# A linear-attention and windowed-attention block on one core: prologue rewritten, last layer norm moved per batch into the second gated stage

### Which function is being tuned?

```python
xn = layernorm(x)                                  # prologue: per token over 128 channels
qkv = xn @ Wqkv + bqkv                             # 16 heads of 8
q = q / max(norm(q over a head's 8 channels), 1e-12)   # the same for k: 64 norms per token pair
feat = exp(clip(q @ omega * sqrt(2 s) - s, -20, 20)) * sqrt(weight / 32)   # 2 x 32 features a head
ctx = causal_linear_attention(feat_q, feat_k, v)
x1 = x + layernorm(ctx @ Wout + bout)
xc = layernorm(x1)
for l in range(2):
    xc = xc + windowed_attention(shift(xc)) @ wo   # stage B
    h = layernorm(shift(xc)) @ w1 + b1             # stage C
    xc = xc + (h_a * gelu(h_g)) @ w2 + b2
result = x1 + layernorm(xc)                        # the end
```

### Which lines change?

Loads get semaphores of their own, in a new order, and the padding buffers are set by VectorE before the first load is in. The inverse norms of batch 0 come from ScalarE's square root with a Newton step on VectorE; batches 1 to 7 keep GpSimd's power. The layer norm of x, its transposes and its copies go batch by batch: batches 0 to 2 in the prologue, batch 3's statistics too, and the others inside stage A's loop. Six products of zeros are put on TensorE in the prologue. The masks and the tables move to the end of stage A. In layer 2 the hardware loops of VectorE and GpSimd in stage C are written out, and the last layer norm goes batch by batch between their steps; its stores are eight instead of four.

```diff
 # GpSimd
+            G.memset(a_vz[:], 0.0).then_inc(a_zeroed, 1)
...
+            x_rstds(0)
+            pool.wait_ge(root_in, 1)
+            G.tensor_tensor(quad_t[:, 4], quad_t[:, 3], power[:, 1:2].broadcast_to([P, A_R]),
+                            ALU.pow).then_inc(root_ready, 1)
+            for b in range(1, FRONT):
+                x_rstds(b)
+            a_head_norms(1)
             for g in range(BATCH + 2):
                 if g >= 2:
                     a_rstds(0, g - 2)
+                if FRONT <= g + 3 < BATCH:
+                    x_rstds(g + 3)
                 if g + 2 < BATCH:
                     a_head_norms(g + 2)
                 if g >= 2:
                     a_rstds(1, g - 2)
+                if g == BATCH - 2:
+                    pool.wait_ge(const_loaded, CONST_LOADS * 16)
+                if BATCH - 2 <= g < BATCH - 2 + DEPTH:
+                    tables(g - (BATCH - 2))
...
+                    for b in range(BATCH - 3):
+                        c_front(b)
+                        if b >= 2:
+                            f_root(b - 2)
+                        if b >= 4:
+                            f_added(b - 4)
+            for b in range(BATCH - 5, BATCH):
+                f_root(b)
+                f_added(b - 2)
+            for b in range(BATCH - 2, BATCH):
+                f_added(b)
 # ScalarE
+            act.wait_ge(zeros_ready, 1)
+            nc.scalar.activation(a_none[:], zeros[:, 0:1], ACT.Sqrt)
+            x_turned_out(0)
+            x_turned_out(1)
+            a_squares(0)
+            act.wait_ge(a_ss_ready, 1)
+            nc.scalar.activation(a_root[:, 0], a_ss[:, 0], ACT.Sqrt).then_inc(root_sb, 1)
             act.wait_ge(feat_bias_ready, 1)
             nc.scalar.activation(feat_ends[:], quad_t[:, 7], ACT.Exp).then_inc(feat_ends_exp, 1)
             a_qkT_out(0)
+            a_squares(1)
+            x_turned_out(2)
 # VectorE
+            V.memset(zeros[:], 0.0).then_inc(zeros_ready, 1)
+            for pad in (c_w1[:, :, HID:HCH * P], c_w2[:, HCH - 1], c_b1[:], hT[:, :, 0:1], b_kT[:, :, 1::UPS, :]):
+                V.memset(pad, 0.0).then_inc(zeroed, 1)
...
             def a_step(g): # for j in range(4)
                     if j == 0 and 2 <= g < BATCH + 2:
                         a_projected(g - 2)
+                    if j == 0 and FRONT <= g + 3 < BATCH:
+                        x_stats(g + 3)
-                    if j == 1 and g + 1 < BATCH:
+                    if j == turn_at(g) and g + 1 < BATCH:     # 2 for g == 0, else 1
                         a_normalised(g + 1)
...
+                    if j == 2 and g + 3 < BATCH:
+                        x_normalised(g + 3)
+                    if j == 1 and g == BATCH:
+                        masks_set()
...
+            def a_norms_inverted():
+                dve.wait_ge(root_sb, 1)
+                n, y, r, ss = a_root[:, 1], a_root[:, 2], a_root[:, 3], a_ss[:, 0]
+                then(V.tensor_scalar(n, a_root[:, 0], 1e-12, None, ALU.max))
+                then(V.reciprocal(y, n))
+                then(mult(r, ss, y))
+                then(V.scalar_tensor_tensor(out=n, in0=r, scalar=-0.5, in1=y, op0=ALU.mult, op1=ALU.mult))
+                then(V.scalar_tensor_tensor(out=r, in0=n, scalar=1.5, in1=y, op0=ALU.add, op1=ALU.mult))
+                then(V.tensor_scalar(a_rn[:, 0], r, 1e12, None, ALU.min))
...
+                    for b in range(BATCH):
+                        c_step(m1 + b, b, min(3, BATCH - 1 - b))
+                        if b >= 1:
+                            f_stats(b - 1)
+                        if b >= 3:
+                            f_normalised(b - 3)
+            f_stats(BATCH - 1)
+            for b in range(BATCH - 3, BATCH):
+                f_normalised(b)
 # TensorE
+            def idle_turns(n):
+                for _ in range(n):
+                    T.matmul(wide[2][:, 512:1024], zeros[:, 0:P], zeros[:], start=True, stop=True)
+            idle_turns(3)
...
+            x_turned(0, wide[0][:, 0:512])
+            a_qkv(0)
+            x_turned(1, wide[0][:, 512:1024])
+            a_qkv(1)
+            idle_turns(3)
             pe.wait_ge(av_sb, UPS)
             a_qk_turned(0)
             a_features(0)
+            x_turned(2, wide[2][:, 0:512])
```

More of the change, by code:

```diff
@@ L133, in build @@
         a_rn = sb("a_rn", [P, 2, UPS * 2 * A_HEADS])
+        a_root = sb("a_root", [P, 4, UPS * 2 * A_HEADS])
+        zeros = sb("zeros", [P, 512])
+        a_none = sb("a_none", [P, 1])
         xn = sb("xn", [P, TILES, CH])
@@ L196, in build @@
         bank = [ctx.enter_context(nc.psum_tensor(f"bank{i}", [P, 512], F32)) for i in range(2)]
-        first_loaded = sem("first_loaded")
-        x_loaded = sem("x_loaded")
+        x_loaded = [sem(f"x_loaded{i}") for i in range(4)]
+        quad_loaded = sem("quad_loaded")
+        ident_loaded = sem("ident_loaded")
+        qkv_w_loaded = sem("qkv_w_loaded")
+        qkv_b_loaded = sem("qkv_b_loaded")
+        feat_loaded = sem("feat_loaded")
+        zeros_ready = sem("zeros_ready")
         const_loaded = sem("const_loaded")
@@ L345, in _, with x_load @@
             xv = x.rearrange("b (u p) c -> p (b u) c", p=P)
[L347 to L350, removed]
-            for r in range(A_R):
[L352 to L357, removed]
+            def x_load(i, lo, hi):
+                sp.dma_start(x1[:, lo:hi, :], xv[:, lo:hi, :]).then_inc(x_loaded[i], 16)
+            x_load(0, 0, UPS)
+            x_load(1, UPS, 2 * UPS)
+            sp.dma_start(quad[:, 0, :], nodes.partition_broadcast(P)).then_inc(quad_loaded, 16)
+            sp.dma_start(quad[:, 1, :], weights.partition_broadcast(P)).then_inc(quad_loaded, 16)
+            sp.dma_start(ident[:], c_ident).then_inc(ident_loaded, 16)
+            sp.dma_start(a_wqkv[:], Wqkv).then_inc(qkv_w_loaded, 16)
+            for r in range(A_R):
+                sp.dma_start(omega_rows[:, r, :], omega[r].rearrange("h d m -> (h d) m")).then_inc(feat_loaded, 16)
+            for dst, src in ((owner, c_owner), (node_sel, c_node)):
+                sp.dma_start(dst[:], src).then_inc(feat_loaded, 16)
+            x_load(2, 2 * UPS, 4 * UPS)
+            sp.dma_start(a_bqkv[:], bqkv.partition_broadcast(P)).then_inc(qkv_b_loaded, 16)
+            x_load(3, 4 * UPS, TILES)
+            for dst, src in ((causal, c_causal), (masks_f, c_masks), (rot_cos, c_rot_cos), (rot_sin, c_rot_sin),
+                             (a_wout, Wout)):
                 sp.dma_start(dst[:], src).then_inc(const_loaded, 16)
@@ L451, in a_head_norms, with x_rstds, tables @@
                 inverse_norm(a_rn[:, b % 2], a_ss[:, b % 2]).then_inc(a_rn_ready, 1)
[L453 to L478, removed]
+            def x_rstds(b):
+                here = slice(b * UPS, (b + 1) * UPS)
+                pool.wait_ge(x_var, b + 1)
+                inverse_root(x_rstd[:, here], x_st2[:, here, 1]).then_inc(x_rstd_ready, 1)
+            def tables(l):
                 for u in range(UPS):
@@ L526, in c_read, with f_root, f_added @@
                     pool.wait_ge(xb_ready, m)
+                def f_root(b):
+                    here = slice(b * UPS, (b + 1) * UPS)
+                    pool.wait_ge(f_var, b + 1)
+                    inverse_root(f_rstd[:, here], f_st2[:, here, 1]).then_inc(f_rstd_ready, 1)
+                def f_added(b):
+                    here = slice(b * UPS, (b + 1) * UPS)
+                    pool.wait_ge(f_normed, b + 1)
+                    G.tensor_tensor(f_y[:, here, :], f_y[:, here, :], x1[:, here, :], ALU.add).then_inc(f_ready, 1)
                 m1 = l * STEPS_C
@@ L539, in _, with c_front @@
                 rstds(m1 + 2)
-                with pool.Fori(0, BATCH - 3) as b:
+                def c_front(b):
                     pool.wait_ge(attn_added, l * STEPS_B + b * UPS + 4 * UPS)
@@ L544, in _ @@
                     rstds(m1 + b + 3)
[L547 to L555, removed]
+                if l < DEPTH - 1:
+                    with pool.Fori(0, BATCH - 3) as b:
+                        c_front(b)
+                else:
+                    for b in range(BATCH - 3):
+                        c_front(b)
+                        if b >= 2:
[7 more added lines that the diff above has]
+                f_added(b)
         @block.scalar
@@ L621, in a_step, with x_turned_out @@
                         a_turned_out(g - 1)
[L623 to L629, removed]
+                    if j == 3 and g + 3 < BATCH:
+                        x_turned_out(g + 3)
+            def x_turned_out(b):
+                act.wait_ge(xnT_all_ps, b + 1)
+                where = (wide[0][:, 0:SEQ], wide[0][:, 512:512 + SEQ], wide[2][:, 0:SEQ])[b] if b < 3 else bank[0][:, 0:SEQ]
+                copy(xt(xnT_all, b, 0, UPS), where.rearrange("p (i t) -> p i t", t=P)).then_inc(xnT_all_sb, 1)
+            act.wait_ge(zeros_ready, 1)
[5 more added lines that the diff above has]
+            nc.scalar.activation(a_root[:, 0], a_ss[:, 0], ACT.Sqrt).then_inc(root_sb, 1)
```

(123 more changed lines are left out.)

37 lines of the change are left out of this document (19 added, 18 removed).

### What did one profiled run look like?

How to read it: one execution, slowest core, us unless ns; L and a number is a source line. 1 busy time by engine, 2 the same in 40 slices (tenths; PEclk the granted TensorE clock), 3 DMA queues, 4 the chain that set the end, 5 groups by cost and what they waited for, 6 DMA issues and landing times.

```text
span 596.6 us, 14007 instructions
## 1 busy us (share of the span) xinstructions
PE 514.1 (86%) x5376; PEld 367.6 (62%) x5376; DVE 452.9 (76%) x898; ACT 343.8 (58%) x786; POOL 272.0 (46%) x222
## 2 busy tenths in 40 slices
PE   1467999999985699999999889868999999988980
PEld 0235566666653357677777778636777777777860
DVE  4747677878875899999999446478999999944546
ACT  1224554555441388888887655248888888764520
POOL 3898667877311433344335333043344323533306
PEclk9968999999997799999999989988999999998995
DMA  6101000000000010111111110001012201100002
GB/s 185 47 0 41 2 2 2 3 1 1 2 2 1 18 37 22 35 38 37 28 30 39 25 65 0 2 18 38 20 38 49 67 19 37 38 21 1 0 0 70
DMA packets 17144, 16.09 MB, mean 27 GB/s; under 512 B 5010, under 2 KB 12604, under 8 KB 17084
## 3 DMA queue, kind: packets, MB, share of 16 engines
q1 hardware_dynamic: 17084, 15.26, 10.5%
HBM read 5.69 MB, written 1.05 MB: 11 GB/s over the span
## 4 chain that ended last, share of the span: by engine, by line
PE 45%; issue 22%; POOLq 18%; POOL 8%; DVE 4%; ACT 3%; DVEq 0%; ACTq 0%
POOLq L440 15%; PE wide L1295 10%; PE wide L1384 5%; PE bank L1405 4%; PE wide L1354 4%; PE wide L1321 4%; PE bank L1295 4%; PE wide L1454 3%; PE wide L1372 2%; PE bank L1372 2%; POOL rstd L429 2%; PE bank L1395 2%; PE wide L1483 2%; PE wide L1340 2%; POOLq L428 1%
## 5 line engine op out<-in xcount | busy, mean ns | idle before, releaser
L439 POOL TENSOR_TENSOR b_rn<-b_ss,power 128x16 f32<-128x16 f32 x32 | 93.6, 2924 | 167.8 <-DVE b_ss L981 167.8
L439 POOL TENSOR_TENSOR a_rn<-a_ss,power 128x64 f32<-128x64 f32 x8 | 84.4, 10550 | 24.6 <-DVE a_ss L819 24.6
L1295 PE MATMUL wide<-b_wqkv,hT 128*128 128x512 f32 x128 | 72.6, 660 | 10.5 <-DVE b_ra L766 9.0
L682 ACT ACTIVATE b_p<-wide,b_mx 128x128 f32<-128x128 f32 x256 | 69.5, 390 | 4.1 <-DVE b_mx L1004 4.1
L1454 PE MATMUL wide<-c_hT,c_w 128*128 128x256 f32 x192 | 51.3, 406 | 5.4 <-ACT c_hT L733 4.4
L586 ACT ACTIVATE a_exp<-wide,feat_bias 128x1024 f32<-128x1024 f32 x32 | 35.7, 1114 | 30.5 <-PE wide L1152 30.0
L1173 PE MATMUL wide<-a_f 64*128 64x128 f32 x768 | 53.1, 286 | 0.0
L1173 PEld LDWEIGHTS wide<-a_f 64*128 64x128 f32 x768 | 47.3, 194 | 6.9 <-issue 5.7
L981 DVE TENSOR_REDUCE b_ss<-b_sq 128x16 f32<-128x1024 f32 x32 | 39.0, 1219 | 15.6 <-ACT b_sq L657 15.4
L766 DVE TENSOR_TENSOR a_S<-wide,causal 128x1024 f32<-128x1024 f32 x32 | 39.1, 1221 | 11.6 <-PE wide L1173 11.6
L1004 DVE TENSOR_REDUCE b_mx<-wide 128x8 f32<-128x1024 f32 x32 | 39.1, 1223 | 9.5 <-PE wide L1354 7.3
(11 more groups left out here) (150 smaller groups left out, 1164.8 us busy)
## 6 DMA issues: line engine op xcount, KB each, us to landing
b_vb<-b_v SPq DMA_DIRECT2D x64, 130.0 KB, 2.3
b_wqkv<-L_ffn_wqkv SPq DMA_DIRECT2D x2, 768.0 KB, 4.7
result<-f_y SPq DMA_DIRECT2D x4, 256.0 KB, 2.3
c_w<-L_ffn_w SPq DMA_DIRECT2D x4, 170.5 KB
x<-L_attn_x SPq DMA_DIRECT2D x1, 512.0 KB, 5.5
b_wo<-L_ffn_wo SPq DMA_DIRECT2D x2, 256.0 KB, 5.4
x<-L_attn_x SPq DMA_DIRECT2D x1, 384.0 KB, 3.8
masks_f<-c_masks SPq DMA_DIRECT2D x1, 256.0 KB, 3.0
```

Of the source, the lines that this page charges most:

```text
L439: G.tensor_tensor(out, x, power[:, 0:1].broadcast_to(list(out.shape)), ALU.pow)
L682: last = nc.scalar.activation(b_p[:, h], wide[2][:, h * KEYS:(h + 1) * KEYS], ACT.Exp, bias=b_mx[:, h:h + 1], scale=-1.0)
L1295: return T.matmul(out, hT[:, i // UPS % 2, at:at + P], b_wqkv[:, a * INNER:(a + 1) * INNER], start=True, stop=True)
```

### How fast was the old version?

| | us |
|---|---|
| median of 3 runs (594.29 to 599.6) | 596.28 |
| the profiled execution's own time | 598.44 |
| its span in the trace | 596.6 |
| TensorE busy | 514.1 |
| VectorE busy | 452.9 |
| ScalarE busy | 343.8 |
| GpSimd busy | 272.0 |
| mean granted TensorE clock, share of full | 0.952 |

### Did it help?

Change in run time: -3.9%.

The changed kernel takes 574.29 us (median of 4 runs, 571.98 to 577.05) against 597.59 for the kernel before on the same chip. The ratio is 0.961, with a 95% interval of 0.956 to 0.966: faster by about 3.9%.

What follows compares the result with a forecast made beforehand. Until batch 2's head norms at 53.37 us a serial prologue, not throughput, was taken to bound the kernel. 596.3 - 19 (prologue) + 6 (loop, masks) - 8 (end) + 4 (stage C) gave about 579; likeliest 578 us, range 567 to 588.

Steps and rivals of the forecast that it cites:

- The prologue gives 19 us.: Prologue: batch 2's power for the head norms starts at 33 to 35 us instead of 53.37, 19 us earlier.
- 7 for loads and order: Prologue: loads awaited singly, statistics taken per batch and masks moved late give about 7 us more.
- The power is on the path, so that taking it away gives its length.: Prologue, batch 0: replacing GpSimd's power by a root and Newton step gains about 10.5 less 2 us.
- The clip of 4.97 us collides with GpSimd's memsets.: Prologue: a clip beside memsets takes 4.97 us, others 0.81; no longer meeting memsets gains about 4 us.
- The extra work in stage A's loop costs 5 us, the masks 1.: Stage A's loop: added statistics and normalising, about 1.4 us a batch for three or four batches, cost 5; masks 1.
- VectorE's lateness at one step of the loop: Stage A's loop: VectorE is already late, taking scores at 133.84 us that ScalarE takes at 133.45.
- The end saves 8 us and costs 4 in stage C.: End: one batch's remaining work needs about 7.5 us, saving 8; added work in the second stage C costs about 4.
- Both ways that the prediction named for this cost: Second stage C: roots and adds ahead of GpSimd's c_x copies, VectorE work ahead of its normalising; about 4 us.
- The forecast's 15.4 us for the end: End: 15.4 us pass from the last xc, begun at 580.81, to the span's end at 596.6.
- The strongest other side: both loops lengthen and eat the gain, 601 us.: Both loops: extra VectorE and GpSimd work lengthens every step, eats the earlier start, ending at 601 us; chance of slower 0.04.

Runs made afterwards that it cites:

- the memsets begun earlier: Kernel before with only batch 0's inverse norms by ScalarE's square root and a Newton step on VectorE: 595.78 us against 597.2, ratio 0.997.

### Why was the prediction right, and which terms were off?

The prediction was 578 us, from 567 to 588, against 574.29 measured. The main cause of the outcome is that the attention loop starts 19.2 us earlier: GpSimd's power for the head norms of batch 2 begins at 34.14 us in place of 53.37. With the new prologue alone the kernel took 576.5 us against 597.2. The rest is the end: with the per-batch last layer norm alone the kernel before took 593.5 us against 598.7.

- *The prologue gives 19 us.* It gave 19.2. The parts were sized by removing a power of 10.5 us less 2 for the square root and Newton step (8.5), the held clip (4) and 7 for loads and order. In the changed kernel with the power put back, batch 2's power started 8.7 us later and the kernel took 581.0 us against 574.3. The kernel before with only the buffers set by VectorE had that start 4.8 us earlier and took 590.7 against 598.7, some 1.7 us of it in a later pass by TensorE's clock (see the last section). What these two do not explain, 19.2 - 8.7 - 4.8 = 5.7 us, was not tried by itself, and the split would be another in another order of the steps; the first bias add of batch 0 alone moved from 16.25 to 10.34, 5.9 us.
- *The power is on the path, so that taking it away gives its length.* That holds only in the new order; in the old one it was misread. In the kernel before, the power's result was there at 30.4 us and VectorE made masks and feature constants until 31.9; with the square root and Newton step alone, the time was 595.8 against 597.2 us, and the normalised q and k did not come earlier (32.45 against 31.87). Two chains ended at nearly the same moment; the power's own gain appears only when the other chain, too, is cut. That the 8.5 us came out is luck in part: the change also took the masks away and drew the constants forward, which the prediction counted as a gain of its own and not as the condition of this one.
- *The clip of 4.97 us collides with GpSimd's memsets.* Shown: 0.97 us with the memsets gone, 2.96 with the memsets begun earlier. Its price was sized at 4 us; batch 2's power gained 4.8, mostly since TensorE's next score products ran at a granted clock of 0.55 after their wait for the held clip, and at 1.00 without it (2.79 against 1.61 us). In the trace of the kernel before and in that with the memsets begun earlier, the clip ended 0.55 us after the last memset (46.23 against 45.68, 44.79 against 44.25). The Trainium skill, page SBUF — State Buffer, section Who interferes with whom, states that VectorE in its two-port modes and GpSimd share one pair of ports, and that the one that comes second is blocked for the whole of the other's instruction. The traces fit a block, as the clip ended at the same distance from the last memset wherever it began; here it lasted through memset after memset. They do not show one for every GpSimd instruction: in the kernel before, a clip of the same shape took its usual 0.81 us inside the power that began at 53.37 us and lasted 10.55 (the row below). In which mode the clips ran no run here shows.

```profile
54.25 0.81 DVE L836 TENSOR_SCALAR a_f<-a_exp,feat_ends 128x1024 f32<-128x1024 f32 x1 [0.96 <-ACT a_exp L586]
```

- *The extra work in stage A's loop costs 5 us, the masks 1.* This is the step that failed. From batch 2's to batch 7's power VectorE got 5.2 us of work more (four statistics of 0.70, four normalisings of 0.60), and it cost 1.1 us; up to the first head norms of stage B (198.11 to 180.50), with the masks, it cost 0.5 more. The step took VectorE's lateness at one step of the loop for lateness at all of them. In the kernel before, the projection of a later batch keeps TensorE busy in that same step, so that TensorE is late as well. The two timelines around one such step, TensorE's products (of the projection, line 1132, and of the features) and VectorE's masks of score blocks, before and then after:

```profile
98.04 1.56 PE L1132 MATMUL bank<-a_wqkv,xnT_all 128*128 128x384 f32 x4
...
98.55 1.22 DVE L766 TENSOR_TENSOR a_S<-wide,causal 128x1024 f32<-128x1024 f32 x1
...
99.53 1.13 PE L1152 MATMUL wide<-a_qkT,omega_pad 64*128 64x512 f32 x4
...
103.03 1.23 DVE L766 TENSOR_TENSOR a_S<-wide,causal 128x1024 f32<-128x1024 f32 x1 [0.36 <-PE wide L1173]
```

```profile
92.66 1.23 DVE L812 TENSOR_TENSOR a_S<-wide,causal 128x1024 f32<-128x1024 f32 x1 [0.19 <-PE wide L1272]
...
98.35 1.22 DVE L812 TENSOR_TENSOR a_S<-wide,causal 128x1024 f32<-128x1024 f32 x1
...
98.64 1.13 PE L1249 MATMUL wide<-a_qkT,omega_pad 64*128 64x512 f32 x4
...
102.14 1.22 DVE L812 TENSOR_TENSOR a_S<-wide,causal 128x1024 f32<-128x1024 f32 x1
```

  After the added statistics TensorE has its products under way 0.3 us after VectorE's start, before 1.0 us, and the step to the next mask takes 3.8 us in place of 4.5. VectorE's wait of 0.36 us for TensorE at that mask is gone. So what VectorE loses in one step it gets back in the next, and the batch's period grows from 17.65 to 18.05 us, not by the 1.3 us of work put in. The changed kernel's own trace bears this out, as a later pass over the same two steps, the last one with transposes, has no statistics in it. With statistics the two steps run from the mask at 92.66 to the one at 102.14; without, as follows:

```profile
110.71 1.23 DVE L812 TENSOR_TENSOR a_S<-wide,causal 128x1024 f32<-128x1024 f32 x1 [0.19 <-PE wide L1272]
...
120.19 1.23 DVE L812 TENSOR_TENSOR a_S<-wide,causal 128x1024 f32<-128x1024 f32 x1 [0.36 <-PE wide L1272]
```

  The two steps take 9.48 us either way (9.27 in the kernel before), so the statistics add nothing there. All this is read from traces; no run took the statistics or the normalising out of the loop.
- *The end saves 8 us and costs 4 in stage C.* It saved 7.3 and cost 3.0. Three steps of the second stage C take 5.8, 5.95 and 5.3 us in place of 4.86, 4.86 and 4.48. Both ways that the prediction named for this cost are in the trace of the changed kernel, here in the second of these steps: GpSimd's root of the last norm ahead of its copy of c_x, and VectorE's extra rows ahead of its c_hn.

```profile
546.13 0.19 POOL L447 TENSOR_TENSOR f_st<-f_st,power 128x2 f32<-128x2 f32 x1
546.47 0.69 POOL L449 TENSOR_TENSOR f_rstd<-f_st,power 128x2 f32<-128x2 f32 x1
...
547.07 0.48 DVE L820 BATCH_NORM_STATS2 f_st<-xc 128x6 f32<-128x128 f32 x2
547.13 0.61 POOL L454 TENSOR_TENSOR c_x<-xc,power 128x256 f32<-128x256 f32 x1
...
547.79 0.98 DVE L827 TENSOR_SCALAR f_y<-xc,f_st,f_rstd 128x128 f32<-128x128 f32 x2
547.80 0.44 PE L1541 MATMUL wide<-ident,c_x 128*128 128x128 f32 x2 [0.98 <-POOL c_x L454]
...
548.69 0.72 DVE L827 TENSOR_SCALAR c_hn<-bank,c_st,c_rstd 128x128 f32<-128x128 f32 x2
...
549.46 0.20 PEld L1555 LDWEIGHTS bank<-ident,c_hn 128*128 128x128 f32 x2 [0.33 <-DVE c_hn L827]
```

  The root takes GpSimd about 1 us, and TensorE's products wait 0.98 us for c_x in the first two steps, which grew by 0.9 and 1.1 us, two thirds of the 3.0; in the first of them VectorE has no normalising of the last norm yet, and TensorE does not wait for c_hn. The third step has no c_x to read; there TensorE's products wait 0.61 us for c_hn, and the step grew by 0.8. Writing out the loop also turned GpSimd's copy of c_x from a copy of 0.40 us into an addition of 0.61. With the new end alone the kernel before showed the same waits; no run took GpSimd's share and VectorE's apart. The forecast's 15.4 us for the end, said to run from the beginning of the last xc (the last sum of stage C), run from its end; counted so, the tail went from 15.4 to 8.05 us, where 7.5 was expected.
- *The strongest other side: both loops lengthen and eat the gain, 601 us.* The loops lengthened by 1.1 and 3.0 us, out of 26.5 gained at the two ends.
- The traces also differ by 1.8 us that no term spoke of: the first pass of the second stage C, 7.2 us before and 5.4 after, by the granted clock of TensorE. It is not counted as the change's (see the last section). Without it the spans differ by 21.9 us, 4.9 more than the 17 to which the forecast's terms (19 and 8 gained, 6 and 4 lost) add up. The loop's term, 6 us against 1.6, is 4.4 of that, and stage C's, 4 against 3.0, another 1; the prologue's term was 0.2 too small and the end's 0.7 too large.

### What carries over to other kernels?

When two chains end at the same wait, cutting one shows almost nothing and cutting the second seems to give everything: look for the instruction that starts with no wait right behind its own engine's work, as well as for the wait. Set padding buffers on the engine that is idle before the first load, and keep memsets of GpSimd away from VectorE's clips. Work added to a loop where two engines take turns at being late can cost less than its length (5.2 us of VectorE's cost 1.1 here), while work put straight ahead of the operand that TensorE waits for costs all of it (a root of about 1 us on GpSimd, 0.98 us of waiting).

### What was not expected of the hardware?

The first pass of stage C, from its first gate product to its second, took 7.05 to 7.22 us in ten cases and 5.37 to 5.53 in six, over the two stages C of eight traces. TensorE stood idle for 2.19 us before the products of this pass in the second stage C both before and after. The stretches of it, first of the kernel before, then of the kernel after (columns: stretch, its length, busy time and count of each engine, granted TensorE clock, share of the transfer engines, GB/s):

```profile
542.00:546.00 4.00, 3.43 (x9) 2.77 (x10) 1.91 (x5) 0.52 (x2) 1.44 (x3) 0.58 0.02 4
```

```profile
524.00:528.00 4.00, 2.92 (x15) 2.52 (x16) 1.91 (x5) 2.00 (x6) 2.02 (x4) 1.00 0.00 0
```

A mean of 0.58 says that most of this stretch ran at 1.2 GHz, where the kernel after had 2.4 GHz throughout; six products took 2.88 us in place of 1.56. One trace can show both: the changed kernel with the power put back took 5.53 us in its first stage C and 7.05 in its second, the kernel before with the buffers set by VectorE 5.53 and 7.22. So up to 1.8 us in either direction per stage C goes with no edit here, and it blurs medians that differ by less. One trace was kept of each kernel, so whether it changes from one execution of a kernel to the next is not shown.

A power on GpSimd over 128x64 elements took 10.55 us, over 128x16 2.92 and over 128x2 0.70, so nearly its whole time goes by the elements of a partition, some 0.16 us each; the square root on ScalarE with the whole Newton step took about 2.2 us for the same 64 (12.58 to 14.74).

Six products of zeros in the prologue halved the time of the first projection (2.92 to 1.56 us) and were worth nothing in the time (574.74 us without them, 574.29 with). TensorE stood idle again for 1.97 us before batch 0's normalised q and k, and from 15 to 25 us the granted clock was 0.50 to 0.57 of full in the changed kernel all the same.
